# Attention on one image quarter: packed f32 keys in four row groups in place of bf16 parts

### What is the reference?

```python
f1 = einsum('oc,bcn->bon', w1, xf) + b1   # queries
f2 = einsum('oc,bcn->bon', w2, xf) + b2   # keys
f3 = einsum('oc,bcn->bon', w3, xf) + b3   # values
A = softmax(einsum('bcn,bcm->bnm', f1, f2), axis=-1)
out = einsum('bcm,bnm->bcn', f3, A) + xf
...
x = x + attention(_gn(x))
```

### What was edited?

Keys and queries become f32 tiles with the four quarters of the image on four groups of 32 partitions. The splitting into bf16 parts goes, with its work on ScalarE, VectorE and GpSimd. A look for maxima is four f32 matmuls in four row groups into four banks, and one reduction over 128x2048; all 16 looks of both query blocks come ahead of the scores. A round of scores is four f32 matmuls in four row groups and four bf16 matmuls that add the negated maxima, for four key tiles; ScalarE still takes 128x1024 at a time. The columns of ones beside the values go: VectorE adds up the exponentials, 128x1024 at a time, and eight small matmuls add up the partitions at the end of a block. The four parts of the weighed values lie in four column groups of one bank and are joined by a matmul. The memsets of ones rows in the dense stage go; seven more small loads stand among the constants.

```diff
 def l3_normed():
+    for h in range(QBLK):
+        v.tensor_scalar(packed_normed[:, here], x_own[:, here], norm[:, NORM_3, 0:1], norm[:, NORM_3, 1:2], ALU.mult, ALU.add)
...
-    if n == 8:
-        v.memset(normed[C:C + 1, :], 1.0).then_inc(ones_set, 1)
-        v.memset(own_normed[C:C + 1, :], 1.0).then_inc(ones_set, 1)
...
-def largest(j, c):
-    v.reduce_max(maxes[:, t, k:k + 1], psum[:, CHUNK_BANKS[j][c % len(CHUNK_BANKS[j])], :], AXIS_X).then_inc(maxed, 1)
+def largest(look):
+    j, t, e = look // (2 * SUBQ), look // 2 % SUBQ, look % 2
+    v.wait_ge(looked, look + 1)
+    v.reduce_max(maxes[:, j, t, e:e + 1], psum[:, 4 * e:4 * e + 4, :].rearrange("p a n -> p (a n)"), AXIS_X).then_inc(maxed, 1)
+def sum_probs(p):
+    v.wait_ge(probs_ready, p + 1)
...
+    v.wait_ge(prob_summed, p)
+    v.tensor_tensor(prob_sums[:, j, :], prob_sums[:, j, :], probs[:, p % 4, :], ALU.add).then_inc(prob_summed, 1)
...
+def exponentials(p):
+    bank = 2 * p % (2 * RING)
+    act.wait_ge(scored, p + 1)
+    wait(act, summed, p // 2 - 1)
+    wait(act, prob_summed, p - 3)
+    act.activation(probs[:, p % 4, :], psum[:, bank:bank + 2, :]..., ACT.Exp).then_inc(probs_ready, 1)
...
+def look_for_maxima(look):
+    wait(pe, maxed, look - 1)
+    for r in range(QUARTERS):
+        last = pe.matmul(psum[:, 4 * e + r, :], queries[QUARTER[r], at:at + P], keys[QUARTER[r], BLK * e:BLK * (e + 1)], start=True, stop=True)
...
-def score(j, n):
-    for i in range(HALF_KEYS):
-        pe.matmul(bank, ka[:, P * t:P * t + P], qa[:, here], start=True, stop=False)
-        last = pe.matmul(bank, kb[:, P * t:P * t + P], qb[:, here], start=False, stop=True)
+def score(g):
+    for r in range(QUARTERS):
+        if r % 2 == 0:
+            wait(pe, probs_ready, 2 * g + r // 2 - RING + 1)
+        pe.matmul(psum[:, banks[r], :], keys[QUARTER[r], P * i:P * i + P], queries[QUARTER[r], here], start=True, stop=False)
+    for r in range(QUARTERS):
+        last = pe.matmul(psum[:, banks[r], :], ones_h[QUARTER[r], :], max_rows[QUARTER[r], here], start=False, stop=True)
...
+def weigh(g):
+    for r in range(QUARTERS):
+        if r % 2 == 0:
+            pe.wait_ge(probs_ready, 2 * g + r // 2 + 1)
+        last = pe.matmul(psum[QUARTER[r], SUM_BANKS[j], :], f3[:, ROUNDS * r + i, :],
+                         probs[:, (2 * g + r // 2) % 4, BLK * (r % 2):BLK * (r % 2 + 1)], start=i == 0, stop=i == ROUNDS - 1)
...
+for look in range(2 * LOOKS):
+    look_for_maxima(look)
+    if look == 2 * SUBQ + 1:
+        turn_maxima(0)
+pe.wait_ge(maxed, 2 * LOOKS)
+for g in range(ROUNDS * QBLOCKS):
+    score(g)
+    if g:
+        weigh(g - 1)
...
+total(1)
+join_values(1)
```

More of the change, by code:

```diff
@@ L69 @@
 KEY_TILES = N // P
-HALF_KEYS = 2
-HALVES_OF = KEY_TILES // HALF_KEYS
 SUBQ = BLK // P
[L73 to L77, removed]
+ROUNDS = KEY_TILES // QUARTERS
+LOOKS = SUBQ * QBLOCKS
+RING = 3
+NM_STEPS = 5
 def build(nc, x, x_packed, off_w, off_b, conv_w, gamma, beta, l1_w, l1_ax, l1_aw, off2_w, off2_b, conv2_w, conv2_b,
@@ L137, in build @@
         gathered = tile_data[:, 0:SLOTS * TAPS * CORNERS * C].rearrange("p (u n) -> p u n", u=SLOTS)
[L141 to L153, removed]
+        keys, queries, packed_normed = (y_all[:, QLEN * i:QLEN * (i + 1)] for i in range(3))
+        max_rows = y_all[:, 3 * QLEN:3 * QLEN + QLEN // 2].bitcast(BF16)
         residual = xs[0:C, QLEN:2 * QLEN]
         flat_quads = quads[:, :, :].rearrange("p b n -> p (b n)")
[L156 to L161, removed]
+        f3 = flat_quads[:, 0:KEY_TILES * C].rearrange("p (t c) -> p t c", t=KEY_TILES)
+        at = KEY_TILES * C
+        probs = flat_quads[:, at:at + 4 * 2 * BLK].rearrange("p (u n) -> p u n", u=4)
+        at += 4 * 2 * BLK
+        prob_sums = flat_quads[:, at:at + 4 * BLK].rearrange("p (j n) -> p j n", j=2)
+        att_values = scratch[:, 0:BLK]
+        att_quotient = [scratch[0:C, BLK * (j + 1):BLK * (j + 2)] for j in range(QBLOCKS)]
+        att_inverse = [scratch[:, 3 * BLK + P * j:3 * BLK + P * (j + 1)] for j in range(QBLOCKS)]
         conv_rep = sb("conv_rep", [P, TAPS, C])
@@ L211, in build @@
         w123_sb = sb("w123_sb", [C + 1, 3 * C])
[L212 removed]
+        w_query = sb("w_query", [P, 4, C])
+        score_bias = sb("score_bias", [P, 2])
+        ones_h = sb("ones_h", [P, P], BF16)
+        ones_f = sb("ones_f", [P, C])
         eps = sb("eps", [B * C, 1])
@@ L307, in build @@
         l1w_tanh = sem("l1w_tanh"); l1w_ready = sem("l1w_ready")
[L308 to L312, removed]
+        picked = sem("own_picked"); packed_ready = sem("packed_normed_ready"); residual_ready = sem("residual_ready")
+        weights_spread = sem("weights_spread")
+        filled = sem("bank_filled"); keys_ready = sem("keys_ready"); queries_ready = sem("queries_ready")
         values_filled = sem("values_filled"); values_read = sem("values_read")
-        chunk_scored = sem("chunk_scored"); maxed = sem("maxed"); nm_steps = sem("nm_steps")
+        looked = sem("scores_for_maxima"); maxed = sem("maxed"); nm_steps = sem("nm_steps")
         nm_ready = sem("nm_ready"); nm_mm = sem("nm_mm"); nm_rows = sem("nm_rows")
-        scored = sem("scores_ready"); probs_ready = sem("probs_ready"); summed = sem("sums_done")
+        scored = sem("scores_ready"); probs_ready = sem("probs_ready"); summed = sem("values_summed"); prob_summed = sem("probs_summed")
         sums_copied = sem("sums_copied"); sum_steps = sem("sum_steps"); x_final = sem("x_final")
+        totals = sem("totals_ready"); inverse_ready = sem("inverse_ready"); joined = sem("values_joined")
         block = ctx.enter_context(nc.Block())
@@ L425, in _ @@
             sp.dma_start(w123_sb[0:C, :], w123).then_inc(consts_loaded, 16)
-            sp.dma_start(w123_sb[C:C + 1, :], b123).then_inc(consts_loaded, 16)
+            for r in range(QUARTERS):
+                for k in range(2):
+                    sp.dma_start(score_bias[QUARTER[r], k:k + 1], b123[:, C * k:C * (k + 1)].rearrange("o c -> c o")).then_inc(consts_loaded, 16)
             sp.dma_start(value_bias[:, 0:1], b123[:, 2 * C:].rearrange("o c -> c o")).then_inc(consts_loaded, 16)
@@ L646, in _ @@
                 pool.wait_ge(samples, TILES)
[L648 to L655, removed]
         @block.vector
@@ L1161, in l3_normed, with queries_and_residual @@
             def l3_normed():
-                n, own = NORM_3, QUARTER[0]
-                scale, bias = norm[own, n, 0:1], norm[own, n, 1:2]
-                v.wait_ge(ones_set, 3)
+                for h in range(QBLK):
+                    here = slice(BLK * h, BLK * h + BLK)
+                    v.tensor_scalar(packed_normed[:, here], x_own[:, here], norm[:, NORM_3, 0:1], norm[:, NORM_3, 1:2],
+                                    ALU.mult, ALU.add).then_inc(packed_ready, 1)
+                own = QUARTER[0]
+                step(v.tensor_scalar(one_more[:, :], norm[own, NORM_3, 0:1], 1.0, None, ALU.add))
+                step(v.tensor_tensor(value_bias[:, 1:2], value_bias[:, 0:1], norm[own, NORM_3, 1:2], ALU.add))
+            def queries_and_residual():
+                for j in range(QBLOCKS):
+                    here = slice(BLK * j, BLK * j + BLK)
+                    v.wait_ge(filled, 2 * (j + 1))
+                    v.tensor_scalar(queries[:, here], psum[:, QUERY_BANKS[j], :], score_bias[:, 0:1], None, ALU.add)\
+                        .then_inc(queries_ready, 1)
                 v.wait_ge(picked, QBLOCKS)
@@ L1168, in l3_normed @@
                     here = slice(BLK * j, BLK * j + BLK)
[L1169 to L1191, removed]
@@ L1209, in negated, with nm_step @@
-                assert len(ops) == NM_STEPS
-                for k, op in enumerate(ops):
-                    op().then_inc(nm_steps, 1)
-                    v.wait_ge(nm_steps, NM_STEPS * j + k + 1)
-                v.tensor_tensor(nm_parts[:, :, 2], neg_max[:, 2, :], nm_parts[:, :, 1], ALU.subtract).then_inc(nm_ready, 1)
+                at = [NM_STEPS * j]
+                def nm_step(ins):
+                    at[0] += 1
+                    ins.then_inc(nm_steps, 1)
+                    v.wait_ge(nm_steps, at[0])
@@ L1215, in divide_sums, with invert_totals @@
+            def invert_totals(j):
+                v.wait_ge(totals, j + 1)
+                v.reciprocal(att_inverse[j], psum[:, TOTAL_BANKS[j], 0:P]).then_inc(inverse_ready, 1)
             def divide_sums(j):
                 here = slice(BLK * j, BLK * j + BLK)
-                at = [3 * j]
-                def sum_step(ins):
-                    at[0] += 1
-                    ins.then_inc(sum_steps, 1)
-                    v.wait_ge(sum_steps, at[0])
-                v.wait_ge(sums_copied, j + 1)
@@ L1226, in divide_sums @@
-                columns = [slice(P * r, P * r + P) for r in range(QUARTERS)]
-                sums = psum[:, SUM_BANKS[j], :]
-                for r in range(QUARTERS):
```

(191 more changed lines are left out.)

102 lines of the change are left out of this document (39 added, 63 removed).

### What did one profiled run look like?

One profiled execution on the slowest core, in us unless ns is written; L12 is line 12 of the kernel. 1 busy time (PEld: TensorE's weight loads), 2 busy tenths in 40 slices (PEclk: granted clock), 3 DMA queues, 4 the chain that ended last, 5 costly groups with the idle time before them and its releaser, 6 DMA issues. The chain is left out here.

```text
span 603.0 us, 9764 instructions; the slowest of 8 cores (595.3 to 603.0 us)
## 1 busy us (share of the span) xinstructions
PE 508.7 (84%) x3762; PEld 297.9 (49%) x3762; DVE 450.6 (75%) x613; ACT 367.5 (61%) x502; POOL 68.9 (11%) x130
## 2 busy tenths in 40 slices
PE   0991899999999992577976999999996499799994
PEld 0351788888888871243543555555553123232221
DVE  5933799999999998766967888788885967675303
ACT  3855666767666753566852888888883264334552
POOL 7967000000000011000000000000000532100000
PEclk9997899999999996778986999999999655599998
DMA  3226764665735400032100000000000000000000
GB/s 78 73 28 109 137 126 110 118 119 99 139 100 137 88 1 2 0 75 59 27 1 1 1 2 3 1 1 2 2 3 3 2 0 1 1 1 0 5 0 4
DMA packets 26428, 25.01 MB, mean 41 GB/s; under 512 B 4838, under 2 KB 25094, under 8 KB 26246
## 3 DMA queue, kind: packets, MB, share of 16 engines
q1 hardware_dynamic: 26374, 24.31, 20.0%
HBM read 20.74 MB, written 1.18 MB: 36 GB/s over the span
## 5 line engine op out<-in xcount | busy, mean ns | idle before, releaser
L770 DVE TENSOR_TENSOR and_products_or_weighted<-psum,tile_data 128x768 f32<-128x768 f32 x96 | 86.5, 949 | 15.5 <-PE psum L1679 12.9
L1852 PE MATMUL psum<-hat_x_odd_or_band_images,e_rows_or_l_or_quad_rows 64*128 64x192 f32 x768 | 93.1, 364 | 2.7 <-DVE tile_data L1088 1.9
L1679 PE MATMUL psum<-e_rows_or_l_or_quad_rows 128*128 128x256 f32 x288 | 68.1, 393 | 14.3 <-ACT e_rows_or_l_or_quad_rows L1332 12.3
L1852 PEld LDWEIGHTS psum<-hat_x_odd_or_band_images,e_rows_or_l_or_quad_rows 64*128 64x128 f32 x768 | 64.5, 197 | 30.3 <-issue 25.5
L1088 DVE TENSOR_TENSOR tile_data<-psum,quads 128x768 f32<-128x768 f32 x64 | 61.1, 954 | 22.9 <-PE psum L1852 22.8
L1463 ACT ACTIVATE quads<-psum,minus_band_rows 128x768 f32<-128x768 f32 x64 | 54.1, 897 | 25.3 <-PE psum L1814 25.2
L1679 PE MATMUL psum<-e_rows_or_l_or_quad_rows,hat_x_odd_or_band_images 128*128 128x256 f32 x288 | 69.1, 386 | 0.0
L1679 PEld LDWEIGHTS psum<-e_rows_or_l_or_quad_rows 128*128 128x128 f32 x288 | 55.8, 198 | 22.1 <-issue 12.4
L1197 DVE TENSOR_REDUCE maxes<-psum 128x1 f32<-128x512 f32 x64 | 41.4, 686 | 21.7 <-PE psum L1957 21.7
L1679 PEld LDWEIGHTS psum<-e_rows_or_l_or_quad_rows,hat_x_odd_or_band_images 128*128 128x128 f32 x288 | 52.4, 190 | 9.3 <-issue 3.0
L1558 ACT ACTIVATE quads<-psum 128x1024 f32<-128x1024 f32 x32 | 32.7, 1023 | 37.3 <-PE psum L1979 37.3
(11 more groups left out here) (236 smaller groups left out, 810.8 us busy)
## 6 DMA issues: line engine op xcount, KB each, us to landing
products_or_attention<-positions SPq DMA_DIRECT2D x30, 576.0 KB, 9.0
products_or_attention<-positions SPq DMA_DIRECT2D x4, 288.0 KB, 14.1
x_of_both_or_own_quarter<-in_x SPq DMA_DIRECT2D x4, 256.0 KB, 4.8
positions<-scratch SPq DMA_DIRECT2D x4, 256.0 KB, 2.1
products_or_attention<-products_or_attention SPq DMA_DIRECT2D x21, 32.0 KB, 1.8
e_rows_or_l_or_quad_rows<-e_rows_or_l_or_quad_rows SPq DMA_DIRECT2D x4, 132.0 KB
x_own_packed<-in_x_packed SPq DMA_DIRECT2D x1, 512.0 KB, 5.0
e_rows_or_l_or_quad_rows<-e_rows_or_l_or_quad_rows SPq DMA_DIRECT2D x4, 104.0 KB
```

Source lines behind the costliest of these rows:

```text
L770: v.tensor_tensor(out4, mixed, weights_of_pairs[:, n, 3 * ky:3 * ky + 3, :, :].rearrange("p k j b -> p k (j b)") [:, :, :, None].to_broadc ...
L1679: last = pe.matmul(MIX[ky][:, PAIR_TAP * kx:PAIR_TAP * (kx + 1)], hat_x[n % 2][:, 3 * ky + kx, :], img_t[:, 2 * n + ky:2 * n + ky + ROWS4, ...
L1852: last = pe.matmul(psum[:, 2 * m + side, UNIT // 4 * u:UNIT // 4 * (u + 1)], windows[mine, u, C * row:C * (row + 4)], hats[mine, u, :, :], ...
```

### How fast was the old version?

| of the profiled execution (605.2 us; span of its slowest core 603.0 us) | |
| --- | --- |
| TensorE (PE) busy | 508.7 us, 84% |
| VectorE (DVE) busy | 450.6 us, 75% |
| ScalarE (ACT) busy | 367.5 us, 61% |
| GpSimd (POOL) busy | 68.9 us, 11% |
| L1987 PE, values weighed, 128 instructions | 34.5 us busy, 618 ns mean |
| L1558 ACT, exponential of 128x1024, 32 instructions | 32.7 us busy, 1023 ns mean |
| L1197 DVE, maximum of 128x512, 64 instructions | 41.4 us busy, 686 ns mean |

### What was expected?

VectorE was to bound both parts of the attention, the last sum ending at 579.5 us instead of 600.9, 21 us off, with perhaps 2 more from dense-stage memsets; likeliest 584 us, range 573 to 598.

### Did it help?

The edit saved 6.0% of the run time.

The changed kernel takes 571.18 us (median, 569.17 to 573.2), the kernel before 607.87 us beside it: the ratio is 0.9403, 95% interval 0.9377 to 0.943. That is 36.7 us off, where 584 with a range of 573 to 598 was predicted: the side was right, the time lies under the range. The profiled execution took 569.17 us, with a span of 567.4 us on its slowest core. All times in this document are of executions in the faster of two states, and those in which the cores of one die ran some per cent longer at a lower granted clock are left out: one of five of the kernel with its memsets in pieces (586.48 us), and three of six of the kernel before beside the last two experiments.

What follows compares the result with a forecast made beforehand.

Steps and rivals of the forecast that it cites:

- The maxima: Attention's first part: one VectorE reduction of 2048 columns takes about 2.2 us, and 16 of them 35 us.
- the sums of 1.22 us: Attention's second part: VectorE's sum of 128x1024 takes about 1.22 us, 1.25 with its wait, times 32 is 40 us.
- The reductions: Start of the attention: four fills cost 6.9 us, values about 3.4, the first look 1.7, so reductions begin near 491.
- from the first scores to the last sum: Attention's second part: first scores start near 528.5 us and the last sum ends at 579.5.
- what leaves VectorE ahead of the attention: Dense stage: the memsets that leave (3.47 us the larger) give perhaps 2 us more, net of new copies.
- VectorE as the bound of both parts: Attention: VectorE bounds the maxima (35 us) and the rounds of scores (43 us with the first block's division).
- a round of four key tiles: Second part: TensorE at full clock needs 0.86 for scores, 0.21 for maxima, 0.86 for weighing: 1.9 us, 31 for 16.
- The sum of VectorE's work: Second part: 32 sums take 40 us, 43 with the first block's division, ending near 574.5 us.
- The way to a slower kernel: Attention: row groups of 32 overlap only in pairs at low clock; looks 55 us, rounds 89, near 650; slower had 0.06.
- A TensorE clock that stays low through the scores: Scores: should the clock stay at 0.50, TensorE needs 61 us for them and the gain is about 10 us.

### Why was the prediction right in its side and wrong in its time?

**The attention itself was sized right, in part by luck.** The prediction had 101.1 us from the normalised scale to the last sum (579.5 - 478.4); the changed kernel took 99.9, the kernel before 122.5. The maxima, 16 of 2048 columns with 2.28 us each, and the sums of 1.22 us came out as read from other shapes. But two misses partly cancel. The reductions began 8.3 us after the scale (473.72 - 465.46) and not 12.6 (491 - 478.4), since all matmuls that form keys and queries but the first ran at the full clock, 0.86 us for 512 columns where 1.72 was reckoned. And from the first scores to the last sum it was 53.2 us (565.35 - 512.12) and not 51.0 (579.5 - 528.5).

**The step that failed is the one on what leaves VectorE ahead of the attention:** "the memsets that leave the dense stage (3.47 us the larger) give perhaps 2 more net of new copies". That term, for two memsets that the change takes out of the convolution ahead of the attention (the dense stage), was mis-sized: it measured 8.7 us between the stages of the two kernels, and 9.4 when the memsets were put back. In the kernel before the two memsets of ones rows (3.47 and 0.91 us on VectorE) and a sum behind them held TensorE idle for 5.35 us, its granted clock fell to 0.50, which is 1.2 of 2.4 GHz, and for about ten microseconds eight matmul instructions took 1.65 us in place of 0.92. With these memsets put back in one go the changed kernel took 580.61 us against 571.18, and the stage 176.6 us against 167.8; cut into ten pieces of 0.48 us they cost 1.3 us of the stage, and the clock stayed at 1.00. Stop and clock were not tried apart; from the rows, TensorE was busy for 9 us at the low clock with matmuls that took 1.65 us for 0.92, so by an estimate about 4 of the 8.7 us are the clock and the rest the stop. The prediction priced the memsets at less than their own length, and asked neither who waits behind them nor what the clock does then. The Trainium skill has it, in "TensorE: Matmul & The Clock Gate", section "HAM oscillation — how this bites in real kernels", that where TensorE waits for DMA between the tiles of a matmul loop, it is throttled and the next tile starts at the low clock. Here the wait was for VectorE, and the trace agrees, with the 0.50 behind the 5.35 us stop.

**A second term was missing altogether: GpSimd's memsets.** The old form of the attention had three of them, 7.97 us in all, right behind the convolution (two for rows of the split keys, one for the columns of ones beside the values), and the prediction, which began its sum at the normalised scale, did not look at what ran before that point. Beside them VectorE's four copies of statistics, 32x12 elements, took 7.61 us where they take 0.69 without them, and everything of the attention waits for those copies. The longest copy was 3550 ns beside memsets of 3507 ns. With the memsets alone put back, into memory that nothing reads, the changed kernel took 579.38 us, 8.2 more, with copies of 7.31 us; and with the two longer memsets made one of 1.80 us the kernel before went to 603.01 us (ratio 0.9898, 0.9851 to 0.9946) and its copies to 2.22 us. The Trainium skill's page "SBUF — State Buffer", section "Who interferes with whom", says that a VectorE instruction in a two-port mode, which copies can enter, shares a pair of ports with GpSimd, and that whoever comes second "fully blocks". The trace agrees in that the copies end with the memsets, 476.76 and 476.74 us; no row shows in which mode the copies ran.

**The main cause of the 36.7 us** is the attention in its new form, 18.0 us (with both sets of memsets put back the changed kernel took 589.92 us against 607.87), and beside it two others: the memsets on VectorE with the clock behind them, 9.4, and the memsets on GpSimd that held VectorE, 8.2. The sum is 35.6. The changed kernel was not timed again beside these runs, so the shares are known to about 3 us each: by the ratios to the kernel before, timed beside each run, the two sets of memsets alone cost 7.7 and 6.8 us, and the two sets together 18.0. By the trace with both sets back, the stretch from the normalised scale to the last sum took 100.5 us in the median of the cores, 22.0 less than the 122.5 of the kernel before. So two fifths to a half of the gain come from memsets that the old form needed, not from the arithmetic.

**Which engine bounds the rounds was wrong, without moving the time much.** The prediction had VectorE as the bound of both parts, the maxima and the rounds of scores, and a round of four key tiles at 1.9 us of TensorE. The maxima are VectorE's, busy 9.98 of 10 us. But a round took TensorE 2.36 us without a gap, and with nearly all of VectorE's summing left out the rounds still took 2.36 and the kernel 565.39 us, 5.8 less. So VectorE's sums trail behind TensorE and are waited for only around the ends of the two blocks of queries (2.36 us at the last totals). The sum of VectorE's work, 43 us predicted, was right all the same for the time at which the last sums end (44.0 us, 515.61 to 559.6), because VectorE falls behind and then sets the end.

**The way to a slower kernel that the prediction named,** row groups of 32 that overlap only in pairs, came about for the bf16 matmuls alone (0.38 to 0.43 us for four of 0.21) and not for the f32 ones (0.97 for four of 0.86). A TensorE clock that stays low through the scores didn't come: it was 0.72 from 512 to 518 us, in the first rounds, and 1.00 in all later ones.

### What carries over to other kernels?

A small serial piece, a memset or a copy between two stages, is priced by who waits behind it: look at the idle time of the bounding engine and, where that is TensorE, at its granted clock in the microseconds after, since 4.4 us of memsets cost 8.8 here, and cut into pieces 1.3. When a change takes work off an engine that looks idle, such as GpSimd, compare the median and the longest duration of the same VectorE instruction over the span; 161 ns in the median and 3550 at the most was there to read in the kernel before. Begin the sum of a change at the first instruction that goes, not at the first that is replaced.

### What did the runs show of the hardware that was not expected?

Four matmuls in four row groups of 32 partitions overlapped well here in f32 and less in bf16. The rounds of the changed kernel (PE: scores in f32, maxima in bf16, values in f32):

```profile
529.74 1.20 PE L1926 MATMUL psum<-products_or_attention 32*128 32x512 f32 x8
...
530.71 0.45 PE L1928 MATMUL psum<-products_or_attention,ones_h 32*128 32x512 bf16 x4
...
531.09 1.06 PE L1938 MATMUL psum<-quads 128*32 128x512 f32 x8
...
532.09 1.25 PE L1926 MATMUL psum<-products_or_attention 32*128 32x512 f32 x8
...
533.05 0.50 PE L1928 MATMUL psum<-products_or_attention,ones_h 32*128 32x512 bf16 x4
...
533.48 1.06 PE L1938 MATMUL psum<-quads 128*32 128x512 f32 x8
```

From start to start the four f32 matmuls of 512 columns take 0.97 us, where one alone takes 0.86 at that clock (the matmuls that form keys and queries in the changed kernel, 468.06 to 468.92), so they overlap 3.5 times. The four bf16 matmuls take 0.38 and 0.43 us, where one alone takes about 0.21 (592.48 to 592.69 in the kernel before): about twice only. This is about half of the 0.4 us by which a round was longer than the predicted 1.9; the scores have 0.1 and the values, with 1.00 for 0.86, another 0.14. The bf16 matmuls are also four times shorter and add to banks that the f32 ones have written; which of these makes them overlap less was not tried.

GpSimd's memset took its time here by elements and not by bytes: 4096 of bf16 on 32 partitions took 3.51 us and 2048 words of f32, the same bytes, 1.80.
